# Pointwise products of a binary convolution on Trainium2: two output channels per product, depthwise sums rounded by ScalarE, norms by transposes

## The chip, the cores and the metric

The kernel runs on one core of a Trainium2 chip. The metric is the device time of one execution in microseconds (us), the median of three runs. PE is the matrix engine (TensorE), DVE the vector engine, ACT the scalar engine, POOL the GpSimd engine, SP the engine that issues most transfers.

## The reference

```python
# layer 0, for every pixel of x (16, 512, 64, 64)
g      = gn(x)                       # 32 groups of 16 channels, eps 1e-5
sim    = (g / |g|) . (dict / |dict|) # 512 dictionary rows
index  = argmax(sim);  replace = (1 - max(sim)) / 2 < 0.625
x      = x + (g if not replace else dict[index])
# layer 1
y      = depthwise3x3(sign(gn(x)), sign(w_dw))     # whole numbers, -9 to 9
z      = pointwise(sign(bn1(y)), sign(w_pw))       # 512 products of +-1, -512 to 512
x      = x + bn2(z)
```

The group norm keeps signs in layer 1 up to the mean, so there the kernel subtracts a mean only.

## The kernel before

Everything is in one program with the instructions of each engine written out by hand; semaphores tie the engines together, and nothing reorders them. An image of 4096 pixels is cut into 8 blocks of 512 pixels; channels lie as 4 chunks (`k`) of 128 partitions. The main loop counts **steps**: a block `g` has 4 steps, `t` = 0 to 3, and an image 32. There are 16 images and one image's worth of steps more for the last convolution, 544 steps.

Layer 0 in a step `t` of block `g`:

- ACT makes chunk `t` of the *next* block: `g_ring` (normalised, fp32), `g_hi` (its fp16 half), `sq_ring` (its squares), and also `g_sel` (normalised values for keeping).
- POOL makes `g_lo = g_ring - g_hi` (`low`), adds up the squares in `sq_sum` (`add_squares`: k = 1 at t = 2, k = 2 at t = 3, k = 3 at t = 1 of the next block), and at t = 0 issues four indirect transfers (`gather`) that fetch the chosen dictionary rows of the block before.
- PE makes 12 products into `sim` (PSUM, two buffers), four transposes of the fetched rows into `back` (PSUM, one buffer), at t = 3 the norms into `misc` and the spread of `kept` into `misc`.
- DVE takes maximum and index from `sim` (`top`, `where`), mixes in kept values (`keep`), adds to `X` (`residual`), takes statistics of the image after next (`chunk_stats`), and at t = 3 takes the norms (`take_norm`) and makes the choice (`choose`), which ends in `row_at`, the row numbers that `gather` waits for.

ACT and POOL are tied by two waits that matter here. `square(g, 1)`, at t = 1, overwrites a buffer and waits until `add_squares(g - 1, 3)` of the same step is done on POOL. `low(g, k)` waits for `g_hi` of the same step.

Layer 1 of the image before runs inside the same steps, a **unit** (16 rows of one channel chunk, 512 pixels of each half image packed as a + 128 b) every second step, always an even one. ACT makes signs (`halves`), POOL packs them (`plane`) and adds the bias to `X`, PE makes nine products into `dwp` (PSUM, two buffers). The sum in `dwp` is 128 times one half's value and the other half's value: DVE's `round_lower` rounds so that the small half stays in `lower`, `take_lower_off` subtracts it, and ACT takes the signs of both (`mids`). After four units PE multiplies by the pointwise signs: 8 groups of 4 products, (output chunk, half image), into `pwp` (PSUM, two buffers); DVE's `finish` scales and adds each to `X`, and SP stores and loads.

In the last 32 steps only layer 1 of the last image is left, a unit each step.

## Time and profile before

| | |
|---|---|
| median of 3 runs | 2742.99 us (2741.64 to 2746.07) |
| profiled execution | 2744.24 us, its span 2742.4 us |
| instructions | 45760 |
| PE, PEld (weight loads) busy | 2656.1 us (97%), 1412.1 us |
| DVE busy | 2472.9 us (90%) |
| ACT busy | 2101.0 us (77%) |
| POOL busy | 2194.0 us (80%) |
| granted TensorE clock | 0.999 of full speed |

The execution lasts 1.8 us longer than its span. Busy time of an engine is the time in which at least one of its instructions ran; instructions overlap a little at their ends, so that durations added up give more than the busy time.

### The profile page before, as it was taken

What the parts mean: (1) busy time and instruction counts of PE and PEld (TensorE: products, weight loads), DVE (VectorE), ACT (ScalarE), POOL (GpSimd) and SP (SyncE); (2) the same over time, 40 slices, a digit from 0 to 9 for tenths busy, and PEclk for the clock granted to TensorE, in tenths of its full rate; (3) what the DMA queues carried; (4) which work ended last, traced back from release to release, by engine and by line L of the source; (5) the groups of instructions that cost most, each with busy time, mean ns of one, the idle gap of its engine ahead of it and who ended that gap; (6) DMA issues with size and microseconds to landing.
All of it is one profiled execution on the core that took longest, in us unless ns stands there. A gap on an engine that the chain in (4) does not pass through costs nothing.

```text
span 2742.4 us, 45760 instructions
## 1 busy us (share of the span) xinstructions
PE 2656.1 (97%) x14192; PEld 1412.1 (51%) x14192; DVE 2472.9 (90%) x5575; ACT 2101.0 (77%) x3270; POOL 2194.0 (80%) x2189
## 2 busy tenths in 40 slices
PE   3989999999999999999999999999999999999989
PEld 1445555555555555555555555555555555555543
DVE  6998999899999999999989999999999989988877
ACT  5777787787878778787777778788787777878765
POOL 2878888788888888888888888887888888888865
PEclk9999999999999999999999999999999999999999
DMA  8344566556656555665665655665665665644334
GB/s 299 97 132 132 202 205 205 198 192 213 214 188 212 200 203 198 221 204 185 215 208 191 227 197 196 205 215 185 215 214 186 210 209 196 206 161 149 122 117 154
DMA packets 244676, 526.29 MB, mean 192 GB/s; under 512 B 22209, under 2 KB 22209, under 8 KB 244418
## 3 DMA queue, kind: packets, MB, share of 16 engines
q1 hardware_dynamic: 201792, 389.07, 39.8%
q0 software_dynamic: 40960, 134.25, 16.5%
q8 instruction: 116, 1.90, 0.3%
q14 instruction: 126, 1.03, 0.1%
q10 hardware_dynamic: 1682, 0.04, 0.0%
HBM read 389.06 MB, written 135.27 MB: 191 GB/s over the span
## 4 chain that ended last, share of the span: by engine, by line
PE 84%; DVE 6%; issue 3%; POOL 3%; DMA 2%; ACT 2%; SPq 0%; ACTq 0%; DVEq 0%; POOLq 0%
PE dwp L945 16%; PE pwp L957 15%; PE sim L901 14%; PE sim L903 14%; PE sim L902 14%; PE back L925 7%; PE misc L887 3%; DMA x_next<-in_x 2%; POOL rows L427 1%; DVE bn L648 1%; PE misc L914 1%; DVE X L773 1%; DVE X L751 1%; POOL g_lo L394 1%; DVE back L743 1%
## 5 line engine op out<-in xcount | busy, mean ns | idle before, releaser
L901 PE MATMUL sim<-dT_hi,g_hi 128*128 128x512 f16 x2048 | 776.1, 379 | 18.5 <-POOL g_lo L394 13.3
L903 PE MATMUL sim<-dT_hi,g_lo 128*128 128x512 f16 x2048 | 776.6, 379 | 0.0
L902 PE MATMUL sim<-dT_lo,g_hi 128*128 128x512 f16 x2048 | 776.5, 379 | 0.0
L516 ACT ACTIVATE sq_ring<-X,aff_q 128x512 f32<-128x512 f32 x512 | 411.9, 805 | 455.0 <-POOL sq_sum L387 455.0
L394 POOL TENSOR_TENSOR g_lo<-g_ring,g_hi 128x512 f16<-128x512 f32 x512 | 594.6, 1161 | 203.8 <-ACT g_hi L511 201.2
L427 POOL DMA_INDIRECT rows<-table,row_at x512 | 494.0, 965 | 254.3 <-DVE row_at L735 119.2
L945 PE MATMUL dwp<-plane,diag 128*128 128x512 bf16 x2304 | 547.3, 382 | 7.7 <-POOL plane L417 6.3
L716 DVE MAX8 tops<-sim 128x8 f32<-128x512 f32 x512 | 354.9, 693 | 149.4 <-PE sim L903 148.8
L957 PE MATMUL pwp<-mid,pw 128*128 128x512 fp8e4 x2048 | 483.8, 379 | 0.4 <-ACT mid L553 0.4
L503 ACT ACTIVATE g_ring<-X,aff_g 128x512 f32<-128x512 f32 x512 | 411.5, 804 | 79.0 <-POOL g_lo L394 77.3
L523 ACT ACTIVATE g_sel<-X,aff 128x512 f32<-128x512 f32 x512 | 411.1, 803 | 20.4 <-DVE back L743 20.0
L743 DVE COPY_PREDICATED back<-misc,g_sel 128x512 f32<-128x512 int32 x512 | 350.9, 685 | 15.7 <-PE back L925 7.0
L773 DVE SCALAR_TENSOR_TENSOR X<-pwp,bn_i,X 128x512 f32<-128x512 f32 x512 | 358.9, 739 | 6.5 <-PE pwp L957 4.2
L721 DVE FIND_INDEX8 top_at<-tops,sim 128x8 uint32<-128x512 f32 x512 | 353.3, 690 | 0.0
L945 PEld LDWEIGHTS dwp<-plane,diag 128*128 128x128 fp8e4 x2304 | 223.5, 97 | 234.8 <-POOL plane L417 7.8
L751 DVE SCALAR_TENSOR_TENSOR X<-back,X 128x512 f32<-128x512 f32 x512 | 343.8, 672 | 0.2
L901 PEld LDWEIGHTS sim<-dT_hi,g_hi 128*128 128x128 f16 x2048 | 213.1, 104 | 246.0 <-issue 21.6
L541 ACT ACTIVATE halves<-X,neg_mean 128x512 bf16<-128x512 f32 (+5 forms) x512 | 338.4, 709 | 0.0
L417 POOL TENSOR_TENSOR plane<-halves 128x512 bf16<-128x512 bf16 (+2 forms) x256 | 296.8, 1159 | 47.8 <-ACT halves L541 37.5
L648 DVE BATCH_NORM_STATS2 bn<-x_next 128x6 f32<-128x512 f32 x448 | 308.3, 688 | 23.8 <-DMA x_next<-in_x 23.2
L387 POOL TENSOR_TENSOR sq_sum<-sq_sum,sq_ring 128x512 f32<-128x512 f32 x256 | 325.4, 1271 | 1.1 <-ACT sq_ring L516 0.9
L903 PEld LDWEIGHTS sim<-dT_hi,g_lo 128*128 128x128 f16 x2048 | 200.0, 98 | 242.6 <-issue 1.0
(92 smaller groups left out, 3354.3 us busy)
## 6 DMA issues: line engine op xcount, KB each, us to landing
x_next<-in_x SPq DMA_DIRECT2D x448, 256.0 KB, 5.8
X<-in_x SPq DMA_DIRECT2D x96, 1024.0 KB, 6.8
out<-X SPq DMA_DIRECT2D x96, 1024.0 KB, 6.1
X<-in_x SPq DMA_DIRECT2D x64, 512.0 KB, 5.8
out<-X SPq DMA_DIRECT2D x64, 512.0 KB, 3.5
rows<-table,row_at POOLq DMA_INDIRECT x512, 5.6
rows<-in_L_conv_negative_dict SPq DMA_DIRECT2D x1, 1024.0 KB, 6.0
X<-in_L_conv_w_pw SPq DMA_DIRECT2D x1, 1024.0 KB, 8.9
```

What stands on the lines that cost most here:

```text
L394: pool.tensor_tensor(g_lo[:, g % 2, k], g_ring[:, k % 2], g_hi[:, g % 2, k], ALU.subtract).then_inc(lo_ok, 1)
L427: pool.indirect_dma_start(rows[:, g % 2, t, :], None, table[:, :], bass.IndirectOffsetOnAxis(row_at[:, g % 2, t:t + 1], 0)).then_inc(gathe ...
L503: a.activation(g_ring[:, k % 2], X[:, slot(g), k, px(b)], ACT.Identity, bias=aff_g[:, slot(g), 1, k:k + 1], scale=aff_g[:, slot(g), 0, k:k ...
L516: a.activation(sq_ring[:, k % 2], X[:, slot(g), k, block_px(g)], ACT.Square, bias=aff_q[:, slot(g), 1, k:k + 1], scale=aff_q[:, slot(g), 0 ...
L523: a.activation(g_sel[:, k % 2], X[:, slot(g), k, block_px(g)], ACT.Identity, bias=aff[:, slot(g), 1, k:k + 1], scale=aff[:, slot(g), 0, k: ...
L743: v.copy_predicated(back[:], misc[:].bitcast(I32), g_sel[:, k % 2]).then_inc(sel_ok, 1)
L773: v.scalar_tensor_tensor(xv, pwp[m % 2][:], bn_i[:, 1, n:n + 1], xv, ALU.mult, ALU.add).then_inc(out_ok, 1)
L901: t_.matmul(sim[t % 2][:], g_h, dT_hi[:, k], start=(k == 0), stop=False)
L902: t_.matmul(sim[t % 2][:], g_h, dT_lo[:, k], start=False, stop=False)
L903: last = t_.matmul(sim[t % 2][:], g_l, dT_hi[:, k], start=False, stop=(k == KC - 1))
L945: last = t_.matmul(dwp[i % 2][:], diag[:, k, tap], plane[:, k, dy:dy + ROWS, dx:dx + W], start=(tap == 0), stop=(tap == 8))
L957: last = t_.matmul(pwp[m % 2][:], pw[:, k, n * P:(n + 1) * P], mid[:, u % 2, k, m // KC], start=(k == 0), stop=(k == KC - 1))
```

## The change

**Pointwise products.** The weights of two output chunks are packed in one fp16 matrix, s0 + s1/1024, and the fp8 signs of 512 pixels go through it once. One group of 4 products gives A + B/1024, where A and B are whole numbers. DVE's `split_pair` rounds A out of it into `whole` (fp16, SBUF), PE subtracts `whole` from the PSUM bank by one more product with a matrix of -1 on the diagonal (`take_whole_off`), and the two `X` updates are `add_first` (from `whole`, in SBUF) and `add_second` (from `pwp`, in PSUM). Since A + B/1024 may lie on a rounding boundary, the rounding point of each output channel is worked out once at the start (`rounding_points`).

**Depthwise sums.** `round_lower` goes from DVE to ACT: a `Copy` with scale 2^-9 into fp8, whose rounding drops all but the upper half. `take_lower_off` is a multiply and subtract on DVE, one step later than before.

**Norms.** Instead of 8 products with a column of ones, PE transposes `sq_sum` (4 transposes) into all 512 columns of `misc`, and DVE's `take_norm` adds up 4 x 128 of them. `choose` has one small operation fewer. The zero row of the table moves to its end. Setup tensors are laid into `sq_sum`, `mid` and `g_sel`.

```diff
 def product_step(q, u, m):
     if q < NI - 2 or (q < NI - 1 and u < NU - 1):
-        return STEPS * (q + 1) + 9 + 2 * KC * (u + 1) + m // 2 * 2
+        return STEPS * (q + 1) + 9 + 2 * KC * (u + 1) + 2 * m
     if q < NI - 1:
-        return STEPS * NI + 8 + m // 4
-    return STEPS * NI + 9 + KC * (u + 1) + m // 2
+        return STEPS * NI + 8 + m
+    return STEPS * NI + 9 + KC * (u + 1) + m
+
+def first_add_step(q, u, m):
+    step = product_step(q, u, m)
+    return step + (3 if step < STEPS * NI + 8 and m % 2 == 0 else 1)
...
+            def round_lower(q, i):
+                act.wait_ge(dw_ok, q * CS + i + 1)
+                a.activation(lower[:, i % 2], dwp[i % 2][:], ACT.Copy, scale=UNIT,
+                             saturate=False).then_inc(lower_ok, 1)
...
+                for q, i in UNITS.get(step - 1, []):
+                    round_lower(q, i)
                 if g + 1 < BLOCKS:
                     norm_chunk(g + 1, t)
...
+            v.tensor_scalar(bn_packed[:], bn_i[:, 1, :], PACK, None, ALU.mult)
+            v.scalar_tensor_tensor(pw[:].rearrange("p k j c -> p (k j) c"), sign_pairs[:, :, 1], 1.0 / PACK,
+                                   sign_pairs[:, :, 0], ALU.mult, ALU.add)
+            v.tensor_tensor(sign_products, sign_pairs[:, :, 1], sign_pairs[:, :, 0],
+                            ALU.mult).then_inc(overlap_in, 1)
...
-                v.tensor_copy(n2[:, g % 2], misc[:, 0:NT]).then_inc(norm_used, 1)
+                v.reduce_sum(n2[:, g % 2], misc[:].rearrange("p (t c) -> p t c", t=NT), AX.X).then_inc(norm_used, 1)
...
-                v.scalar_tensor_tensor(taken[:], q_min[:], Q_FACTOR, n2[:, s], ALU.mult,
-                                       ALU.is_lt).then_inc(pick, 1)
-                dve.wait_ge(pick, 4 * g + 2)
-                v.tensor_scalar(kept[:, s], taken[:], -1.0, 1.0, ALU.mult, ALU.add).then_inc(pick, 1)
-                v.scalar_tensor_tensor(row_at[:, s], top_at[:, s, :, 0], 1.0, taken[:], ALU.add,
-                                       ALU.mult).then_inc(pick, 1)
+                v.scalar_tensor_tensor(kept[:, s], q_min[:], Q_FACTOR, n2[:, s], ALU.mult,
+                                       ALU.is_ge).then_inc(pick, 1)
+                dve.wait_ge(pick, 3 * g + 2)
+                v.scalar_tensor_tensor(row_at[:, s], kept[:, s], float(ND), top_at[:, s, :, 0], ALU.mult,
+                                       ALU.max).then_inc(pick, 1)
...
-            def round_lower(q, i):
-                dve.wait_ge(dw_ok, q * CS + i + 1)
-                at_least(dve, mid_ok, 2 * (q * CS + i - 1))
-                v.tensor_scalar(lower[:, i % 2], dwp[i % 2][:], ROUND, ROUND, ALU.add,
-                                ALU.subtract).then_inc(lower_ok, 1)
             def take_lower_off(q, i):
                 dve.wait_ge(lower_ok, q * CS + i + 1)
-                v.tensor_tensor(dwp[i % 2][:], dwp[i % 2][:], lower[:, i % 2],
-                                ALU.subtract).then_inc(upper_ok, 1)
+                v.scalar_tensor_tensor(dwp[i % 2][:], lower[:, i % 2], -1.0 / UNIT, dwp[i % 2][:], ALU.mult,
+                                       ALU.add).then_inc(upper_ok, 1)
-            def finish(q, u, m):
-                n = m % KC
-                dve.wait_ge(pw_ok, 2 * CS * q + 2 * KC * u + m + 1)
-                dve.wait_ge(bias_ok, q * CS + KC * u + n + 1)
-                xv = X[:, q % 2, n, px(u + m // KC * NU)]
-                v.scalar_tensor_tensor(xv, pwp[m % 2][:], bn_i[:, 1, n:n + 1], xv, ALU.mult,
-                                       ALU.add).then_inc(out_ok, 1)
+            def split_pair(q, u, m):
+                n, j = q * CS + KC * u + m, m % 2
+                dve.wait_ge(pw_ok, n + 1)
+                at_least(dve, first_ok, n - 1)
+                at_least(dve, rest_ok, n - 1)
+                v.tensor_scalar(whole[:, j], pwp[j][:], round_at[:, j:j + 1], round_at[:, j:j + 1], ALU.add,
+                                ALU.subtract).then_inc(whole_ok, 1)
+            def add_first(q, u, m):
+                n, k = q * CS + KC * u + m, 2 * (m % 2)
+                dve.wait_ge(whole_ok, n + 1)
+                dve.wait_ge(bias_ok, q * CS + KC * u + k + 1)
+                xv = X[:, q % 2, k, px(u + m // 2 * NU)]
+                v.scalar_tensor_tensor(xv, whole[:, m % 2], bn_i[:, 1, k:k + 1], xv, ALU.mult,
+                                       ALU.add).then_inc(first_ok, 1)
+            def add_second(q, u, m):
+                n, k = q * CS + KC * u + m, 2 * (m % 2) + 1
+                dve.wait_ge(rest_ok, n + 1)
+                dve.wait_ge(bias_ok, q * CS + KC * u + k + 1)
+                xv = X[:, q % 2, k, px(u + m // 2 * NU)]
+                v.scalar_tensor_tensor(xv, pwp[m % 2][:], bn_packed[:, k:k + 1], xv, ALU.mult,
+                                       ALU.add).then_inc(second_ok, 1)
...
-                    last = t_.matmul(misc[:, t:t + 1], sq_sum[:, g % 2, t * P:(t + 1) * P], ones[:],
-                                     start=True, stop=True)
+                    last = t_.transpose(misc[:, t * P:(t + 1) * P], sq_sum[:, g % 2, t * P:(t + 1) * P],
+                                        ident[:])
...
             def pointwise(q, u, m):
-                n = m % KC
+                n, j = q * CS + KC * u + m, m % 2
                 if m == 0:
                     pe.wait_ge(mid_ok, 2 * (q * CS + KC * (u + 1)))
-                pe.wait_ge(out_ok, 2 * CS * q + 2 * KC * u + m + 1)
+                at_least(pe, second_ok, n - 1)
                 for k in range(KC):
-                    last = t_.matmul(pwp[m % 2][:], pw[:, k, n * P:(n + 1) * P],
-                                     mid[:, u % 2, k, m // KC], start=(k == 0), stop=(k == KC - 1))
+                    last = t_.matmul(pwp[j][:], pw[:, k, j], mid[:, u % 2, k, m // 2], start=(k == 0),
+                                     stop=(k == KC - 1))
                 last.then_inc(pw_ok, 1)
+            def take_whole_off(q, u, m):
+                pe.wait_ge(whole_ok, q * CS + KC * u + m + 1)
+                t_.matmul(pwp[m % 2][:], minus16[:], whole[:, m % 2], start=False, stop=True,
+                          skip_group_check=True).then_inc(rest_ok, 1)
```

On ACT, two steps of the steady part before, an odd one and the even one behind it (L541 signs, L503 `g_ring`, L523 `g_sel`, L511 `g_hi`, L516 squares, L553 signs of the depthwise sums):

```order
L541 ACTIVATE halves<-X,neg_mean 128x448
L503 ACTIVATE g_ring<-X,aff_g 128x512 [waits lo_ok,loaded0_0]
L523 ACTIVATE g_sel<-X,aff 128x512 [waits sel_ok]
L511 ACTIVATE g_hi<-g_ring 128x512 [waits g_ok,sim_ok]
L516 ACTIVATE sq_ring<-X,aff_q 128x512 [waits acc]
L503 ACTIVATE g_ring<-X,aff_g 128x512 [waits lo_ok,loaded4_0]
L553 ACTIVATE mid<-lower,bn_b,bn_i 128x512 [waits pw_ok,lower_ok]
L553 ACTIVATE mid<-dwp,bn_b,bn_upper 128x512 [waits pw_ok,upper_ok]
```

The same place of the changed kernel:

```order
L572 ACTIVATE halves<-X,neg_mean 128x512
L582 ACTIVATE lower<-dwp 128x512 [waits dw_ok]
L534 ACTIVATE g_ring<-X,aff_g 128x512 [waits lo_ok,loaded2_0]
L554 ACTIVATE g_sel<-X,aff 128x512 [waits sel_ok]
L542 ACTIVATE g_hi<-g_ring 128x512 [waits g_ok,sim_ok]
L547 ACTIVATE sq_ring<-X,aff_q 128x512 [waits acc]
L534 ACTIVATE g_ring<-X,aff_g 128x512 [waits lo_ok,loaded6_0]
L590 ACTIVATE mid<-lower,bn_b,bn_lower 128x512 [waits pw_ok,lower_ok]
```

The rounding (L582) stands ahead of `g_ring` and `g_hi` in every odd step, and waits for the depthwise products of the even step before.

On DVE, the end of `choose` and the step t = 0 behind it, before:

```order
L735 SCALAR_TENSOR_TENSOR row_at<-top_at,taken 128x4
L648 BN_STATS bn<-x_next 128x6 [waits streamed0]
L773 SCALAR_TENSOR_TENSOR X<-pwp,bn_i,X 128x512 [waits bias_ok,pw_ok] x2
L716 MAX tops<-sim 128x8 [waits sim_ok]
L743 COPY_PREDICATED back<-misc,g_sel 128x512 [waits back_ok,gsel_ok,kept_ok]
L721 MAX_INDEX top_at<-tops,sim 128x8 [waits top_ok]
L751 SCALAR_TENSOR_TENSOR X,x_sums<-back,X 128x512 [waits sel_ok]
L648 BN_STATS bn<-x_next 128x6 [waits streamed1]
```

and in the changed kernel, for every block:

```order
L787 SCALAR_TENSOR_TENSOR row_at<-kept,top_at 128x4 [waits pick]
L701 BN_STATS bn<-x_next 128x6 [waits streamed0]
L809 SCALAR_TENSOR_TENSOR dwp<-lower,dwp 128x512 [waits lower_ok]
L818 TENSOR_SCALAR whole<-pwp,round_at 128x512 [waits rest_ok,first_ok,pw_ok]
L769 MAX tops<-sim 128x8 [waits sim_ok]
L795 COPY_PREDICATED back<-misc,g_sel 128x512 [waits back_ok,gsel_ok,kept_ok]
L774 MAX_INDEX top_at<-tops,sim 128x8 [waits top_ok]
L827 SCALAR_TENSOR_TENSOR X<-whole,bn_i,X 128x512 [waits bias_ok,whole_ok]
L803 SCALAR_TENSOR_TENSOR X,x_sums<-back,X 128x512 [waits sel_ok]
L827 SCALAR_TENSOR_TENSOR X<-whole,bn_i,X 128x512 [waits bias_ok,whole_ok]
L701 BN_STATS bn<-x_next 128x6 [waits streamed1]
```

Both `add_first` of a block (L827) come in this one step, around `residual` (L803); their 512-element inputs `whole` and `X` are both in SBUF, which no 512-element DVE instruction of the kernel before has.

## Rows read from the trace of the kernel before

**Rows 1.** The page, part 1: busy time of engines

```profile
PE 2656.1 (97%) x14192; PEld 1412.1 (51%) x14192; DVE 2472.9 (90%) x5575; ACT 2101.0 (77%) x3270; POOL 2194.0 (80%) x2189
```

**Rows 2.** Busy time in one image's stretch: PE, PEld, DVE, ACT, POOL

```profile
1000.00:1161.00 161.00, 161.00 (x869) 86.41 (x867) 150.00 (x342) 127.44 (x198) 132.75 (x133) 1.00 0.59 202
```

**Rows 3.** The instructions of L784, one in each image: duration (ns), first and last start

```profile
L784 DVE TENSOR_SCALAR neg_mean<-dwp x16: 143/144/151, 198.6 to 2665.1; 128x4 f32<-128x4 f32 x16
```

**Rows 4.** Waits, longest in total: us, times, longest

```profile
ACT sq_ring L516 <- POOL sq_sum L387: 455.0, 128, 5.0
POOL g_lo L394 <- ACT g_hi L511: 201.2, 243, 45.1
POOL rows L427 <- DVE row_at L735: 119.2, 116, 8.0
POOL rows L427 <- issue: 105.8, 348, 0.3
```

**Rows 5.** Timeline of POOL over one block: start, duration, [idle before]

```profile
1038.26 1.27 POOL L387 TENSOR_TENSOR sq_sum<-sq_sum,sq_ring 128x512 f32<-128x512 f32 x1
...
1043.82 1.16 POOL L394 TENSOR_TENSOR g_lo<-g_ring,g_hi 128x512 f16<-128x512 f32 x1 [0.95 <-ACT g_hi L511]
...
1048.26 1.16 POOL L394 TENSOR_TENSOR g_lo<-g_ring,g_hi 128x512 f16<-128x512 f32 x1 [0.84 <-ACT g_hi L511]
1049.38 1.28 POOL L417 TENSOR_TENSOR plane<-halves 128x576 bf16<-128x576 bf16 x1
1051.21 1.00 POOL L427 DMA_INDIRECT rows<-table,row_at  x1 [0.56 <-DVE row_at L735]
...
1058.33 1.27 POOL L387 TENSOR_TENSOR sq_sum<-sq_sum,sq_ring 128x512 f32<-128x512 f32 x1
```

**Rows 6.** Timeline of ACT over the same block

```profile
1039.56 0.81 ACT L516 ACTIVATE sq_ring<-X,aff_q 128x512 f32<-128x512 f32 x1 [3.15 <-POOL sq_sum L387]
...
1047.50 0.62 ACT L511 ACTIVATE g_hi<-g_ring 128x512 f16<-128x512 f32 x1
```

**Rows 7.** Groups by line and form: busy us, mean ns, idle before

```profile
L957 PE MATMUL pwp<-mid,pw 128*128 128x512 fp8e4 x2048 | 483.8, 379 | 0.4 <-ACT mid L553 0.4
...
L773 DVE SCALAR_TENSOR_TENSOR X<-pwp,bn_i,X 128x512 f32<-128x512 f32 x512 | 358.9, 739 | 6.5 <-PE pwp L957 4.2
...
L553 ACT ACTIVATE mid<-dwp,bn_b,bn_upper 128x512 fp8e4<-128x512 f32 x256 | 194.8, 761 | 15.9 <-DVE dwp L764 15.9
...
L758 DVE TENSOR_SCALAR lower<-dwp 128x512 bf16<-128x512 f32 x256 | 172.6, 674 | 20.0 <-PE dwp L945 19.9
...
L486 ACT ACTIVATE dT_hi<-sim 128x512 f16<-128x512 f32 x4 | 2.4, 597 | 6.9 <-PE sim L864 6.9
```

**Rows 8.** Instructions of two small DVE lines: min/median/max ns

```profile
L731 DVE SCALAR_TENSOR_TENSOR taken<-q_min,n x128: 161/164/1203, 67.1 to 2640.6; 128x4 f32<-128x4 f32 x128
L711 DVE COPY n<-misc x128: 143/153/164, 64.0 to 2636.5; 128x4 f32<-128x4 f32 x128
```

**Rows 9.** Timeline of DVE, beside the POOL instruction of 1049.38

```profile
1049.47 1.20 DVE L731 SCALAR_TENSOR_TENSOR taken<-q_min,n 128x4 f32<-128x4 f32 x1
```

**Rows 10.** Timeline of DVE at the start

```profile
28.65 14.33 DVE L648 BATCH_NORM_STATS2 bn<-X 128x6 f32<-128x512 f32 x24
```

**Rows 11.** The chain that ended last, near the end: start, duration

```profile
2601.25 0.44 PE back L925 x4
...
2635.65 0.79 PE misc L887 x8
...
2670.74 3.61 PE pwp L957 x16
...
2698.70 1.96 PE dwp L945 x9
2700.66 1.73 PE pwp L957 x8
...
2730.48 7.57 PE pwp L957 x32
```

More of the change, by code:

```diff
@@ L165, in conv_net @@
         halves = sb("halves", [P, 2, 2, ROWS + 1, W], BF16)
-        lower = sb("lower", [P, 2, BP], BF16)
+        lower = sb("lower", [P, 2, BP], FP8)
+        whole = sb("whole", [P, 2, BP], FP16)
         mid = sb("mid", [P, 2, KC, 2, BP], FP8)
@@ L179, in conv_net @@
         q_min = sb("q_min", [P, NT], FP32)
-        taken = sb("taken", [P, NT], FP32)
         kept = sb("kept", [P, 2, NT], BF16)
@@ L816, in _ @@
                     group_variance(p + 1)
-                for q, i in UNITS.get(step - 1, []):
-                    round_lower(q, i)
-                for q, u, m in PRODUCTS.get(step - 1, []):
-                    finish(q, u, m)
-                for q, i in UNITS.get(step - 1, []):
+                for q, i in UNITS.get(step - 2, []):
                     take_lower_off(q, i)
+                for q, u, m in SPLITS.get(step, []):
+                    split_pair(q, u, m)
+                for q, u, m in SECOND_ADDS.get(step, []):
+                    add_second(q, u, m)
                 if g < BLOCKS:
@@ L832, in _ @@
                     where(g, t)
+                for q, u, m in FIRST_ADDS.get(step, [])[:1]:
+                    add_first(q, u, m)
                 if returned(step):
                     residual(*returned(step))
+                for q, u, m in FIRST_ADDS.get(step, [])[1:]:
+                    add_first(q, u, m)
                 if after == 3:
@@ L982, in _ @@
                     pointwise(q, u, m)
+                for q, u, m in SPLITS.get(step, []):
+                    take_whole_off(q, u, m)
                 if after == 2:
```

131 lines of the change are left out of this document (84 added, 47 removed).

## The prediction

> **What bounds the kernel now.** I read the page's busy times first: PE 97%, DVE 90%, POOL 80%, ACT 77% of the span [rows 1]. Then the busy time of one image's stretch in the middle: PE 161.00 of 161 us, DVE 150.00, POOL 132.75, ACT 127.44 [rows 2]. PE has no gap at all there. L784 runs once in an image, so its first and last start give the pace: (2665.1 - 198.6) / 15 = 164.4 us an image, 20.55 us a block of four steps [rows 3]. In that unit PE works 20.55 us, DVE 150.00 / 161 x 20.55 = 19.15 us.
>
> A first look says: take work off PE, and the block falls to DVE's 19.15. The waits say otherwise. ACT waits for POOL's `sq_sum` once in each block, 455.0 us over 128 blocks, and POOL waits for ACT's `g_hi` 201.2 us, 243 times, so about twice in a block [rows 4]. Two engines that wait for each other in turn form a loop, and a loop can be full while both are idle a fifth of the time. The timeline shows one turn. POOL ends the third addition of squares at 1038.26 + 1.27 = 1039.53 [rows 5]; ACT, idle for 3.15 us, starts at 1039.56 [rows 6]. ACT then works without a gap up to `g_hi` of t = 2, for which POOL waits 0.95 us until 1043.82, and on to `g_hi` of t = 3 at 1047.50 + 0.62 = 1048.12 [rows 6], for which POOL waits 0.84 until 1048.26 [rows 5]. From there POOL works alone: `g_lo`, packing to 1050.66, four gathers, `g_lo`, packing, and the next third addition, which ends at 1058.33 + 1.27 = 1059.60 [rows 5]. One turn is 20.07 us. The only wait in it that comes from PE and DVE is that for `row_at`, 0.56 us [rows 5]; 0.30 of such a wait stays in any case, since each gather has 105.8 / 348 = 0.30 us of issue before it [rows 4]. So this loop needs 20.07 - 0.26 = 19.81 us. Over the whole run the same comes out: the wait for `row_at` is 119.2 / 116 = 1.03 us, less 0.30 is 0.73 [rows 4], and 20.55 - 0.73 = 19.82 us. The loop has 0.73 us a block less to do than PE; that is all that PE's relief can bring unless the loop itself gets shorter.
>
> **PE.** Removed in a block: 16 pointwise products; added: 8 and 2 for `take_whole_off`. Eight take 1.73 us in the chain, 0.216 each [rows 11]; 6 x 0.216 = 1.30 us. The norms went as 8 products in 0.79 us, and four transposes of the same size take 0.44 [rows 11]: 0.35 us. PE falls from 20.55 to 18.90 us a block. If PE alone set the pace, that would be 118 blocks (steps 40 to 511, those with both layers) x 1.65 = 195 us.
>
> **DVE.** In a block two roundings of 0.674 go and two `split_pair` of the same form come; four `finish` of 0.739 are replaced by two `add_first` and two `add_second`, which I price alike, with the kind of `L773` [rows 7]. `take_norm` reads 512 PSUM columns in place of 4: as a rounding does, 0.67, against 0.153 [rows 7, 8]; +0.52. `choose` loses one small operation, about -0.16 (the small ones take 0.16) [rows 8]. Sum 19.15 + 0.36 = 19.5 us, without waits of its own. It stays under the loop.
>
> **ACT and the loop.** The rounding comes to ACT, one in two steps. Nothing in the trace is just that, but L486 is close: PSUM, 512 fp32 columns, `Copy` to a narrow type with no per-channel scale, 0.597 us; the sign of the same bank with per-channel scale and bias takes 0.761 [rows 7]. The price lies between 0.5 (neighbouring instructions overlap at their ends) and 0.76; I take 0.55. What counts is where it stands: ahead of `g_ring` and `g_hi` in odd steps. At t = 1 it is free, since ACT idles some 3 us behind it [rows 6]. At t = 3 it lies between the two `g_hi`, where POOL already waits 0.84 us [rows 5], and nothing covers it. The loop grows to 19.82 + 0.55 = 20.37 us. ACT's total is no limit. The later `take_lower_off` delays the sign of the upper half by up to a step; at t = 0 ACT's idle time before the third addition covers it, at t = 2 it would lie in the loop: DVE reaches that step well before ACT as long as DVE has its 0.9 us of slack, so I put it at 0, with 0.3 as the other bound.
>
> A block thus goes from 20.55 to 20.37: 118 x 0.18 = 21 us gained.
>
> **Port.** `add_first` is the first 512-element DVE instruction with both inputs in SBUF. The trace holds small ones. `taken` (L731) reads two SBUF operands: median 0.164 us, longest 1.203, while L711, which reads PSUM, is never over 0.164 [rows 8]. The one of 1049.47 took 1.20 us, to 1050.67 [rows 9]; POOL's packing ran from 1049.38 to 1050.66 [rows 5]. So such an instruction waits out the POOL instruction that is running. The Trainium skill, "SBUF — State Buffer", section "Who interferes with whom", has the rule: a DVE instruction with two SBUF inputs contends with a GpSimd one that reads SBUF, and the second to start is blocked entirely. By that rule POOL also stands still while an `add_first` runs. What the rows give as bounds: nothing, if both fall beside the gathers, and for DVE 1.04 us each (1.203 - 0.164), for POOL 0.74 each (the length of an addition) [rows 7, 8]. In the order, they come 4 and 5.3 us behind `row_at`; POOL's gathers last 5 us from there, so both mostly meet gathers, of which no row shows that they block. I take 0 for POOL and keep the bounds.
>
> **Start and end.** Packing the weights and `sign_products` are two DVE instructions of 1024 elements ahead of the statistics, which run without a gap at 14.33 / 24 = 0.597 us for 512 [rows 10] and on which the start hangs: +2 x 1.19 = 2.4 us. In the last 32 steps PE sets the pace with 1.96 + 1.73 = 3.69 us a unit [rows 11]. PE's share becomes 1.96 + 0.86 + 0.22 = 3.04, but ACT now does rounding (waits for this unit's nine products) and then both signs of the unit before (for which the next nine wait): 1.96 + 0.60 + 2 x 0.76 = 4.1 us [rows 7, 11]. Over 12 units +5; the lumps of 16 products of the image before (3.61 us, two of them) [rows 11] are spread, about -5; the last 32 products in 7.57 us [rows 11] become four rounds product, split, subtraction, addition of some 2.3 us: +1.5. Sum of the end +1.5, with -6 and +8 as bounds.
>
> Sum: 2744.2 (the profiled execution: span 2742.4 and 1.8 around it) - 21 + 2.4 + 1.5 = 2727. The median lies 1.2 lower than that execution: 2726. The first block of each image, in which POOL waits for a mean that comes through PE and DVE, should gain a little more, some 2 us in all: **2724 us**.
>
> **Rivals.**
> 1. *The port decides; slower.* POOL has no slack in the new loop, so each block pays in full what an `add_first` holds it up. With one of the two meeting a POOL instruction that reads SBUF, 0.74 us: 20.37 + 0.74 = 21.1, 118 x 0.56 = 66 us over before, 2810. It tips over at 0.2 us a block. For it: rows 8 and 9, and DVE's slack of 0.9 us is eaten by two waits of 0.5, after which the additions fall later, beside `g_lo`. The page's rule gives this time if gathers or `g_lo` are met; the trace agrees on DVE's side. Against: the place beside the gathers. Between this and the forecast lie all smaller hold-ups, down to *no change*: 0.1 to 0.2 us a block, 2737 to 2749.
> 2. *The loop is not that stiff.* If the rounding hides in POOL's wait of t = 3 or the waits of ACT shrink with a faster PE and DVE, the loop stays at 19.82 and the gain is 118 x 0.73 = 86 us: 2662. Against: ACT has no gap between 1039.56 and 1048.12 in which it could.
> 3. *DVE becomes the bound* at 19.5 and two waits of 1.04 each, 21.6: as slow as the first. At 0.2 each it is hidden.
> 4. *PE's relief is worth its 1.65 us*: 2550. The loop excludes it.
>
> **Chances.** Forecast with its near surroundings, 2706 to 2737: 0.48. Rival 1 or 3, over 2749: 0.26. No change: 0.12. Rival 2, wholly or in part: 0.13; rival 4: 0.01. The time is the forecast's; the range goes to 2690 below (half of rival 2's way) and 2775 above (the port for about a third of an instruction a block). A measurement of this kernel can tell 0.2%, 5.5 us, from no change.
>
> **What would show it.** PE busy falls from 2656 to about 2460 us while the span hardly moves; the interval of the once-an-image line is 163.0 us in place of 164.4; POOL's wait for `g_hi` rises from 201 us by about 118 x 0.55 = 65; its wait for `row_at` is nearly the issue time alone; ACT's wait for `sq_sum` falls. `add_first` with a median well over 0.74 us, or POOL instructions longer than the 1.16 and 1.27 of now, would speak for rival 1. I am wrong if ACT starts `g_hi` of t = 3 no later after the third addition than before.

## The result: 3056 us, 11% slower

The changed kernel takes 3056.12 us (median of 4 runs, 3053.40 to 3058.56) against 2743.89 us for the kernel before (4 runs beside it). The ratio is 1.114, 95% interval 1.112 to 1.116. The forecast was 2724 us, and the range ended at 2775.

**The page after.** The first lines answer to [rows 1]; then come the chain and some of the costliest groups (line, engine, operation, output and inputs, count | busy us, mean ns | idle before, and what ended it):

```profile
PE 2562.2 (84%) x12920; PEld 1287.1 (42%) x12920; DVE 2834.4 (93%) x5455; ACT 2243.9 (73%) x3526; POOL 2253.6 (74%) x2190
...
DVE 54%; issue 22%; PE 13%; POOL 4%; ACT 4%; DMA 2%; DVEq 0%; SPq 0%; ACTq 0%; POOLq 0%
...
L993 PE MATMUL back<-ident,rows 128*128 128x128 f32 x2048 | 330.5, 286 | 327.0 <-DVE X L803 324.9
...
L827 DVE SCALAR_TENSOR_TENSOR X<-whole,bn_i,X 128x512 f32<-128x512 f16 x256 | 486.6, 1901 | 0.0
```

PE has its relief (84% of a longer span), and the chain that ended last is now DVE's. One group stands out: L827, `add_first`, takes 1901 ns in the mean. The view of that line gives least, median and longest:

```profile
L827 DVE SCALAR_TENSOR_TENSOR X<-whole,bn_i,X x256: 726/743/8127, 269.1 to 3052.1; 128x512 f32<-128x512 f16 x128
```

Of the 256, 149 take under 0.9 us, one 1.3, 80 from 2.0 to 2.4, and 26 over 7. Together they are 486.6 - 256 x 0.740 = 297 us too long, and the span grew by 3056.8 - 2742.4 = 314.

**The middle.** The once-an-image line, which answers to [rows 3], and the window that answers to [rows 2]:

```profile
L847 DVE TENSOR_SCALAR neg_mean<-dwp x16: 142/144/151, 199.9 to 2964.2; 128x4 f32<-128x4 f32 x16
```

```profile
1000.00:1161.00 161.00, 139.31 (x710) 70.21 (x709) 154.21 (x300) 121.14 (x191) 123.82 (x121) 0.97 0.56 181
```

An image takes (2964.2 - 199.9) / 15 = 184.3 us, a block 23.04 us (before 20.55). DVE is busy 154.21 / 161 x 23.04 = 22.07 us of it (22.0 over three whole images), and the forecast had 19.5.

**Waits**, to be held against [rows 4] (us in total, times, longest):

```profile
POOL g_lo L423 <- ACT g_hi L542: 464.3, 243, 46.1
PEld back L993 <- DVE X L803: 416.0, 202, 8.1
ACT mid L590 <- DVE dwp L809: 394.7, 151, 6.8
PE back L993 <- DVE X L803: 324.9, 116, 7.7
ACT sq_ring L547 <- POOL sq_sum L416: 260.8, 128, 4.2
POOL rows L456 <- DVE row_at L787: 120.5, 116, 6.1
```

PE and ACT now wait for DVE, up to 8.1 us at once, and POOL waits for ACT behind them. The granted clock follows: it stood at its lower level, 1.2 GHz, for 35 stretches of 3 to 10 us, 242 us in all (9 us in the kernel before), and one such stretch begins behind each of the 26 long additions, after PE has waited for DVE. What that adds to the time was not separated from the waits.

**Where it happens.** The timeline around a long addition, DVE's and POOL's rows (start, duration):

```profile
406.22 0.73 DVE L827 SCALAR_TENSOR_TENSOR X<-whole,bn_i,X 128x512 f32<-128x512 f16 x1
406.61 1.17 POOL L456 DMA_INDIRECT rows<-table,row_at  x1 [0.30 <-issue]
...
407.48 8.02 DVE L827 SCALAR_TENSOR_TENSOR X<-whole,bn_i,X 128x512 f32<-128x512 f16 x1
407.79 1.17 POOL L423 TENSOR_TENSOR g_lo<-g_ring,g_hi 128x512 f16<-128x512 f32 x1
408.91 1.29 POOL L446 TENSOR_TENSOR plane<-halves 128x576 bf16<-128x576 bf16 x1
410.13 1.27 POOL L416 TENSOR_TENSOR sq_sum<-sq_sum,sq_ring 128x512 f32<-128x512 f32 x1
411.37 1.15 POOL L423 TENSOR_TENSOR g_lo<-g_ring,g_hi 128x512 f16<-128x512 f32 x1
...
412.50 1.22 POOL L432 TENSOR_SCALAR X<-X,bn_b 128x1152 f32<-128x1152 f32 x1
413.70 1.25 POOL L416 TENSOR_TENSOR sq_sum<-sq_ring 128x512 f32<-128x512 f32 x1
415.43 0.68 DVE L701 BATCH_NORM_STATS2 bn<-x_next 128x6 f32<-128x512 f32 x1
```

The first addition of the pair lies beside the gathers and takes 0.73 us. The second starts at 407.48, 0.31 us before POOL's `g_lo`, and ends only at 415.50, after six POOL instructions that follow each other without a gap and keep their usual length. It doesn't wait out one instruction; it waits out the whole run. All 106 additions that took 2 us or more were recorded as starting 0.30 to 0.71 us ahead of a `g_lo`. All 26 long ones lie over this same run of six (`g_lo`, `plane`, `sq_sum`, `g_lo`, the bias, `sq_sum`), two in each of 13 images. The more frequent case has a COPY behind `g_lo`:

```profile
1466.38 2.04 DVE L827 SCALAR_TENSOR_TENSOR X<-whole,bn_i,X 128x512 f32<-128x512 f16 x1
...
1466.69 1.17 POOL L423 TENSOR_TENSOR g_lo<-g_ring,g_hi 128x512 f16<-128x512 f32 x1
1467.80 0.77 POOL L442 COPY plane<-plane 128x132 bf16<-128x132 bf16 x1
```

Here DVE gets in after one instruction, and the COPY pays: 0.77 us (294 ns in the mean before, 495 now). By the records POOL does not pause between the two: `g_lo` ends at 1467.86, the COPY starts at 1467.80, and the addition ends at 1468.42, before the COPY does.

### The profile page after: what moved, and what is told of

Read it like the earlier page. It is cut to its first block, busy times and chain, and to the rows that moved or that the text cites. A ratio compares the mean times of both kernels' runs of the same rounds, so it can differ in the third digit from the quotient of the medians.

```text
span 3056.8 us, 43514 instructions
## 1 busy us (share of the span) xinstructions
PE 2562.2 (84%) x12920; PEld 1287.1 (42%) x12920; DVE 2834.4 (93%) x5455; ACT 2243.9 (73%) x3526; POOL 2253.6 (74%) x2190
## 4 chain that ended last, share of the span: by engine, by line
DVE 54%; issue 22%; PE 13%; POOL 4%; ACT 4%; DMA 2%; DVEq 0%; SPq 0%; ACTq 0%; POOLq 0%
DVE X L803 9%; DVE bn L701 8%; DVE tops L769 6%; DVE back L795 6%; DVE X L827 6%; PE dwp L1013 5%; DVE whole L818 4%; DVE X L836 4%; DVE top_at L774 2%; DVE dwp L809 2%; PE back L993 2%; POOL rows L456 2%; DVE n L764 2%; DMA x_next<-in_x 1%; DVE kept L784 1%
## 5 line engine op out<-in xcount | busy, mean ns | idle before, releaser
L456 POOL DMA_INDIRECT rows<-table,row_at x512 | 514.1, 1004 | 239.3 <-DVE row_at L787 120.5
L1013 PE MATMUL dwp<-plane,diag 128*128 128x512 bf16 x2304 | 597.4, 408 | 25.1 <-ACT mid L590 16.0
L993 PE MATMUL back<-ident,rows 128*128 128x128 f32 x2048 | 330.5, 286 | 327.0 <-DVE X L803 324.9
L590 ACT ACTIVATE mid<-dwp,bn_b,bn_upper 128x512 fp8e4<-128x512 f32 x256 | 198.5, 775 | 398.7 <-DVE dwp L809 394.7
L827 DVE SCALAR_TENSOR_TENSOR X<-whole,bn_i,X 128x512 f32<-128x512 f16 x256 | 486.6, 1901 | 0.0
L993 PEld LDWEIGHTS back<-ident,rows 128*128 128x128 f32 x2048 | 238.8, 145 | 451.5 <-DVE X L803 416.0
L795 DVE COPY_PREDICATED back<-misc,g_sel 128x512 f32<-128x512 int32 x512 | 350.0, 684 | 45.0 <-PE back L993 42.2
L1013 PEld LDWEIGHTS dwp<-plane,diag 128*128 128x128 fp8e4 x2304 | 235.1, 103 | 290.0 <-issue 81.9
L803 DVE SCALAR_TENSOR_TENSOR X<-back,X 128x512 f32<-128x512 f32 x512 | 344.4, 673 | 0.2
L542 ACT ACTIVATE g_hi<-g_ring 128x512 f16<-128x512 f32 x512 | 316.6, 618 | 0.4
```

The source lines that it names most:

```text
L456: pool.indirect_dma_start(rows[:, g % 2, t, :], None, table[:, :], bass.IndirectOffsetOnAxis(row_at[:, g % 2, t:t + 1], 0)).then_inc(gathe ...
L795: v.copy_predicated(back[:], misc[:].bitcast(I32), g_sel[:, k % 2]).then_inc(sel_ok, 1)
L803: v.scalar_tensor_tensor(xv, back[:], 1.0, xv, ALU.mult, ALU.add, accum_out=x_sums[:, k, g % NB:g % NB + 1]).then_inc(x1_ok, 1)
L827: v.scalar_tensor_tensor(xv, whole[:, m % 2], bn_i[:, 1, k:k + 1], xv, ALU.mult, ALU.add).then_inc(first_ok, 1)
L993: last = t_.transpose(back[:, t * P:(t + 1) * P], rows[:, g % 2, t, k * P:(k + 1) * P], ident[:])
L1013: last = t_.matmul(dwp[i % 2][:], diag[:, k, tap], plane[:, k, dy:dy + ROWS, dx:dx + W], start=(tap == 0), stop=(tap == 8))
```

## The experiments

Each ratio is to the kernel before, run on the same chip in the same set; its interval of 95% stands in brackets.

### 1. Is it the operand in SBUF?

**adds_psum.** `add_first` takes an operand from PSUM, so it no longer has two in SBUF. It adds the wrong values.

```diff
-v.scalar_tensor_tensor(xv, whole[:, m % 2], bn_i[:, 1, k:k + 1], xv, ALU.mult, ALU.add)
+v.scalar_tensor_tensor(xv, misc[:], bn_i[:, 1, k:k + 1], xv, ALU.mult, ALU.add)
```

> add_first reads a PSUM bank (misc) in place of whole, so that only one of its inputs lies in SBUF; the place in the order and all else is as in the changed kernel (the added values are not those of the reference). Theory PORT (the loss is what add_first waits for POOL: 486.6 us busy less 256 x 0.74 = 297 us, against a loss of 312 us): all add_first take 0.74 us, the time falls to 2720 to 2760 us. Rival WORK (DVE simply has too much to do and the late take_lower_off and the longer norms hold up ACT and PE; the waits of add_first fill time that would be idle anyway): it stays over 2950 us.

Measured: 2813.91 us, 1.026 [1.024, 1.028]. The longest of the 256 is now 752 ns:

```profile
L827 DVE SCALAR_TENSOR_TENSOR X<-misc,bn_i,X x256: 727/742/752, 270.4 to 2812.7; 128x512 f32<-128x512 f32 x128
```

The two SBUF operands make the wait, and 242 us hang on it. But 73 us over the kernel before remain, outside the expected 2720 to 2760: there is a second cause.

### 2. Does another place help?

**adds_early.** Both additions stand at the start of a block's first step, behind `split_pair`, where POOL is at the gathers.

```diff
 for q, u, m in SPLITS.get(step, []):
     split_pair(q, u, m)
+for q, u, m in FIRST_ADDS.get(step, []):
+    add_first(q, u, m)
 for q, u, m in SECOND_ADDS.get(step, []):
     add_second(q, u, m)
```

(and the two places behind `where` and `residual` are empty).

> Both add_first of a block go to the start of their step, right behind split_pair, some 2 us behind row_at, while POOL issues its gathers. PORT, with gathers that leave the second read path free (first add_first of each pair took 0.74 us beside a gather): all take 0.74 us, the time is as in adds_psum within 1%, 2720 to 2770 us, and the ACT-POOL loop of the prediction sets the pace, 20.4 us a block. Rival GATHER (the gathers block as well, only the moment was lucky): many take 1.7 us or more, time over 2850 us. WORK: over 2950 us.

Measured: 2815.74 us, 1.027 [1.025, 1.029]. The additions take 793 ns in the mean, the longest 1764. 57 of them lie wholly inside a gather and take 0.74 us each. The place is enough: this kernel computes all that the changed one does and stands where adds_psum stands.

**adds_early_round_late.** On top of it, ACT's rounding at t = 3 comes behind `g_hi`.

```diff
 high(g + 1, t)
+if t == NT - 1:
+    for q, i in UNITS.get(step - 1, []):
+        round_lower(q, i)
 square(g + 1, t)
```

(and it no longer stands ahead of `norm_chunk` there.)

> As adds_early, and at t = 3 ACT rounds the depthwise sums behind g_hi, out of the ACT-POOL loop. LOOP (the loop sets the pace once the port is out of the way): 0.5 us a block less than adds_early, down to DVE's work of about 19.9 us: 2670 to 2710 us. Rival DVE-BOUND (DVE already sets it in adds_early): the same as adds_early within 0.3%.

Measured: 2790.99 us, 1.017 [1.016, 1.019]. So the rounding did lie in the loop: out of it, 25 us. That is far from the 2670 to 2710 expected: something else still held the kernel.

### 3. What lets the waiting addition in?

**copy_first.** The changed kernel, with a small COPY on POOL, and a wait for it, ahead of the packs of units with u = 0, which have none of their own. All 26 additions of over 7 us met such a run.

```diff
+if not u:
+    pool.tensor_copy(spare[:], halves[:, i % 2, 0, 0:2]).then_inc(spared, 1)
+    pool.wait_ge(spared, q * KC + k + 1)
```

> The changed kernel, and POOL makes a small COPY (two rows to a spare tile) and waits for it ahead of the packing of the first four units of an image too, as it does ahead of all others. In the changed kernel the add_first of just these blocks take 8 us, the others 2.0. HANDOVER (a waiting DVE instruction gets its turn only where POOL pauses, and the wait behind the COPY is such a pause): the 8 us ones become 2.0 us, 26 x 6 = 156 us less and what hung on them, 2870 to 2920 us. Rival PHASE (in these blocks the additions fall at another moment for a reason of their own, the COPY has no part in it): within 1% of 3056 us.

Measured: 2942.01 us, 1.074 [1.072, 1.076]. The longest addition is 2424 ns. One instruction more on POOL saves 114 us (at least 136 was expected). But was it the COPY, or the pause that the wait makes?

```profile
381.71 2.03 DVE L832 SCALAR_TENSOR_TENSOR X<-whole,bn_i,X 128x512 f32<-128x512 f16 x1
...
383.13 0.77 POOL L447 COPY spare<-halves 128x128 bf16<-128x128 bf16 x1
...
383.98 1.28 POOL L451 TENSOR_TENSOR plane<-halves 128x576 bf16<-128x576 bf16 x1
```

The addition ends at 383.74. The pause comes behind the COPY, from 383.90 to 383.98, too late to have let it in; `g_lo`, ahead of the COPY, ends at 383.19, and there is no pause between them.

**wait_ahead.** The pause alone:

```diff
+if not u and i and q < NI - 1:
+    g, t = (unit_step(q, i) - 1) // NT, (unit_step(q, i) - 1) % NT
+    pool.wait_ge(lo_ok, KC * (g + 1) + (t if t == 1 else t + 1))
```

> Edit: the changed kernel with one wait more on POOL, for its own g_lo just issued, ahead of each pack of a unit with u = 0 (all but the first unit of an image); no COPY. It tells what in copy_first (2942.01, 114 us under the changed kernel's 3056) let the waiting DVE instruction go. PAUSE theory (any moment in which POOL has no instruction at the port is enough, and a wait for its own result makes one): the adds of 7 to 8 us fall to 2 to 4, 2930 to 2980. COPY theory (it is the COPY, with one input, that lets DVE in): the long adds stay, 3045 to 3065.

Measured: 2935.80 us, 1.071 [1.069, 1.073]. The place of the first long addition (7.81 us in the changed kernel), now with POOL waiting for its own `g_lo`:

```profile
379.55 2.03 DVE L830 SCALAR_TENSOR_TENSOR X<-whole,bn_i,X 128x512 f32<-128x512 f16 x1
...
379.86 1.17 POOL L423 TENSOR_TENSOR g_lo<-g_ring,g_hi 128x512 f16<-128x512 f32 x1
381.17 1.55 POOL L449 TENSOR_TENSOR plane<-halves 128x576 bf16<-128x576 bf16 x1
```

POOL is idle for 0.14 us (381.03 to 381.17), and that is enough: the 7.81 us become 2.03, and the pack pays with 1.55 in place of 1.28 us. So two things let the addition in: such a pause, whatever comes behind it, and a COPY even without one. Between the six instructions of the run neither stood. A pause is not the whole rule: once, at 2975.23 of the changed kernel, an addition got in between a pack and a bias with no pause recorded (1.34 us, the bias 1.66). What makes a COPY give way and the bias of the run of six not was not tried.

### 4. The second cause

In adds_early_round_late DVE waits 69.2 us in 22 waits, longest 5.0, for the chunk of the next image whose statistics it takes; in the changed kernel it was 8.1 us. DVE's row of such a wait, and SP's rows ahead of it (of each group the start, the duration, what is transferred):

```profile
1069.93 0.69 DVE L705 BATCH_NORM_STATS2 bn<-x_next 128x6 f32<-128x512 f32 x1 [3.21 <-DMA x_next<-in_x]
```

```profile
1059.90 0.40 SPq L356 DMA_DIRECT2D out<-X  x1
1060.34 0.47 SPq L340 DMA_DIRECT2D X<-in_x  x1
1060.85 3.13 SPq L346 DMA_DIRECT2D x_next<-in_x  x2
1064.34 0.40 SPq L356 DMA_DIRECT2D out<-X  x1
1064.78 0.85 SPq L340 DMA_DIRECT2D X<-in_x  x1
```

In the last quarter of an image a store and a load of X are issued in one step, with two `x_next` behind them. DVE wanted the chunk at 1066.7 and got it at 1069.9. Three kernels, all on adds_early_round_late:

**no_next** leaves the transfers of `x_next` out but for the first two, DVE waits for those alone, and the statistics are those of old data.

```diff
-if p > 1:
+if p == 2 and n < 2:
     stream(p, n)
```

> Edit: adds_early_round_late (2790.99 us) with the x_next transfers left out but for the first two: chunk_stats of the third image on reads whatever stands in x_next, so the output isn't the reference's. TRANSFER theory (what is left over the loop of about 20 us a block is DVE waiting once an image for x_next, 69 us in 22 waits of up to 5.0): 2720 to 2740 us, the DVE wait for x_next 0, the last wait on L822 for PE's pwp (35 us) gone with it. OTHER theory (the once-an-image work of DVE, group means and spreads, or PE, sets it): 2775 to 2795, the waits move to another semaphore.

**loads_3** and **loads_5** only issue the loads of X later, by one step (`step + 3`, below) and by three (`step + 5`).

```diff
-loads = by_step((step + 2, (q + 2, b, i)) for step, (q, b, i) in ready if q + 2 < NI)
+loads = by_step((step + 3, (q + 2, b, i)) for step, (q, b, i) in ready if q + 2 < NI)
```

> Edit: adds_early_round_late with every load of X one step later (three steps behind its store's step in place of two), so that a load is no longer issued in the step of the next store. TRANSFER-BY-BUNCHING theory: x_next's late landing comes of stores and loads issued together ahead of it; apart by a step, the wait falls from 69 us to 20 to 45 and the time to 2745 to 2775. BANDWIDTH theory (the transfers together are too many in this stretch, however ordered): 2785 to 2800.

> Edit: adds_early_round_late with every load of X three steps later (five behind its store's step). BUNCHING theory: waits for x_next 0 to 30 us, 2725 to 2755, so that this kernel ends near the kernel before (2741). BANDWIDTH theory: 2785 to 2800.

Measured: no_next 2730.05 us (0.995 [0.994, 0.997]), loads_3 2733.49 (0.997 [0.996, 0.998]), loads_5 2733.43 (0.997 [0.996, 0.998]). DVE waits 15.4 and 2.6 us for `x_next` in the last two. Taking the transfers out gives only 3.4 us more than issuing the loads later (which did better than the 2745 to 2775 expected), so it was the time of issue and not the bytes, and it was worth 57.5 us (57 by the ratios, the two runs being of different sets). loads_3 is 0.3% under the kernel before, but that kernel with the same edit is too (before_loads_3, 0.997, below): the two are level.

**changed_loads_3**, the changed kernel with the same one-line edit:

> Edit: the changed kernel (3056 us) with the loads of X one step later, nothing else. ADDITIVE theory (the 57 us that the later loads gave back in adds_early_round_late are there in any version): 2995 to 3005. HIDDEN theory (the changed kernel waited for x_next only 8.1 us in all, since DVE was late anyway, so the two causes overlap): 3040 to 3057.

Measured: 3053.75 us, 1.114 [1.112, 1.115]: nothing. DVE was late there by itself, and the chunks had landed. The second cause was hidden behind the first.

**adds_early_loads_3**, both cured, the rounding where the change put it:

> Edit: both adds of the whole part at the start of the block (as adds_early, 2815.74 us) and the loads of X one step later; ACT's rounding stays where the change put it. This is the changed kernel with both surprises taken out, so it tests the step of the prediction that made the forecast: ACT-POOL loop of 20.37 us a block with the rounding in it, 2724. By the runs so far (rounding taken out of the loop is worth 25 us, 2815.7 to 2791.0; loads_3 is 2733.5): 2753 to 2763, which would put the loop step 25 to 40 us too low. If the forecast's loop holds: 2720 to 2730.

Measured: 2755.84 us, 1.005 [1.003, 1.006]. Its once-an-image line:

```profile
L847 DVE TENSOR_SCALAR neg_mean<-dwp x16: 141/143/151, 199.8 to 2655.6; 128x4 f32<-128x4 f32 x16
```

That is (2655.6 - 199.8) / 15 = 163.7 us an image; the forecast was 163.0. The middle is nearly as forecast (11 us over it in 15 images), and yet the whole is 32 us over the forecast.

### 5. The end

The last gather tells where the middle ends. Its start is the last number of these lines, of before, of adds_early_loads_3, and of tail_order (below):

```profile
L427 POOL DMA_INDIRECT rows<-table,row_at x512: 945/949/1134, 68.8 to 2645.7; - x171
```

```profile
L456 POOL DMA_INDIRECT rows<-table,row_at x512: 942/947/1513, 70.2 to 2637.4; - x171
```

```profile
L456 POOL DMA_INDIRECT rows<-table,row_at x512: 942/948/1442, 69.8 to 2591.6; - x171
```

From there to the end before takes 2742.4 - 2645.7 = 96.7 us, adds_early_loads_3 2754.5 - 2637.4 = 117.1, and the changed kernel 113.0. The difference between the first two spans, 12.1 us, is +1.4 at the start, -9.7 in the middle and +20.4 at the end.

**high_sooner** (on loads_3: ACT makes `g_hi` ahead of `g_sel`, and no longer behind it) was meant for the middle:

```diff
+if g + 1 < BLOCKS:
+    high(g + 1, t)
 if returned(step + 1):
     g_again(*returned(step + 1))
```

> Edit: adds early, rounding late, loads_3 (2733.49 us) and ACT's g_hi (high) ahead of g_sel (g_again) in every step, 0.80 us sooner, since POOL's low waits for it 208 us in 242 waits (1.29 us a block) and g_sel is wanted only in the next step. LOOP theory (ACT and POOL set the block): 0.2 to 0.6 us a block less, 2665 to 2712. DVE theory (DVE is 93% busy and sets most of what is left): 2722 to 2735.

Measured: 2710.72 us, 0.989 [0.987, 0.990]. It is 23 us faster than loads_3, which is the loop's side; the middle falls to 160.8 us an image. Its end, PE's and DVE's rows:

```profile
2689.19 0.81 DVE L823 TENSOR_SCALAR whole<-pwp,round_at 128x512 f16<-128x512 f32 x1 [2.05 <-PE pwp L1028]
2690.04 0.75 DVE L832 SCALAR_TENSOR_TENSOR X<-whole,bn_i,X 128x512 f32<-128x512 f16 x1
2690.71 0.74 DVE L841 SCALAR_TENSOR_TENSOR X<-pwp,bn_packed,X 128x512 f32<-128x512 f32 x1
...
2691.51 1.89 PE L1028 MATMUL pwp<-mid,pw 128*128 128x512 fp8e4 x4 [1.93 <-DVE X L841]
2693.19 0.63 PE L1034 MATMUL pwp<-whole,minus 128*128 128x512 f16 x1
2693.43 0.81 DVE L823 TENSOR_SCALAR whole<-pwp,round_at 128x512 f16<-128x512 f32 x1 [1.98 <-PE pwp L1028]
```

Split, first addition, second addition, product, split: one ring of 2693.43 - 2689.19 = 4.24 us a pair, in which DVE waits 2 us for the product and PE 1.9 us for the second addition. The subtraction of a pair stands behind the next product, which waits for the second addition of the pair before.

Two things in this ring are not the changed kernel's. adds_early put the first addition ahead of the second in the last 32 steps as well; in the changed kernel the second comes first, and the ring takes 3047.21 - 3044.61 = 2.60 us:

```profile
3044.61 0.81 DVE L818 TENSOR_SCALAR whole<-pwp,round_at 128x512 f16<-128x512 f32 x1 [0.47 <-PE pwp L1025]
3045.34 0.74 DVE L836 SCALAR_TENSOR_TENSOR X<-pwp,bn_packed,X 128x512 f32<-128x512 f32 x1
...
3047.21 0.81 DVE L818 TENSOR_SCALAR whole<-pwp,round_at 128x512 f16<-128x512 f32 x1 [0.47 <-PE pwp L1025]
```

And in high_sooner the granted clock fell to 0.50, 1.2 GHz, at 2685.6, after a stretch of 16 us in which PE was busy for 10.8; a product of four takes 1.89 us there and 1.03 at full clock (PEclk is the third number from the end):

```profile
2686.00:2709.00 23.00, 9.84 (x21) 2.44 (x21) 10.69 (x15) 0.00 (x0) 0.00 (x0) 0.50 0.43 162
```

The one ring of this order at full clock, just ahead, took 3.39 us. So of the 4.24, about 0.85 is the clock and 0.8 the place of the first addition.

**tail_order** turns this round in the last 32 steps: subtraction ahead of the product on PE, second addition ahead of the split on DVE.

```diff
+if g >= BLOCKS:
+    for q, u, m in SPLITS.get(step, []):
+        take_whole_off(q, u, m)
 for q, u, m in PRODUCTS.get(step, []):
     pointwise(q, u, m)
```

> Edit: high_sooner (2710.72 us) with two orders changed in the last 32 steps alone, where no block of the bank is left: PE takes the rounded half off (take_whole_off) ahead of the next product in place of behind it, and DVE makes the second addition ahead of the split. TAIL theory (the 20 us by which every version of the change takes longer from the last gather to the end, 121 us against 101, is a ring of product, split, first and second addition of 4.24 us a pair, since the subtraction stands behind the next product): the pairs at the very end take 2.6 to 3.4 us, 2696 to 2706. Rival (the tail goes by ACT's signs and rounding, 4.27 us a unit, and only that): 2708 to 2712.

Measured: 2700.55 us, 0.985 [0.984, 0.987], 10.2 us less than high_sooner (9.6 by the ratios, since the two ran in different sets). DVE's rows of one pair and the next:

```profile
2686.71 0.80 DVE L823 TENSOR_SCALAR whole<-pwp,round_at 128x512 f16<-128x512 f32 x1
2687.55 0.75 DVE L832 SCALAR_TENSOR_TENSOR X<-whole,bn_i,X 128x512 f32<-128x512 f16 x1
2688.21 0.75 DVE L841 SCALAR_TENSOR_TENSOR X<-pwp,bn_packed,X 128x512 f32<-128x512 f32 x1
2688.88 0.80 DVE L823 TENSOR_SCALAR whole<-pwp,round_at 128x512 f16<-128x512 f32 x1
```

2.17 us a pair, DVE without a gap, and the end takes 2698.8 - 2591.6 = 107.2 us. The clock stayed at full speed up to 2696.5, and a product shows it:

```profile
2687.79 1.03 PE L1032 MATMUL pwp<-mid,pw 128*128 128x512 fp8e4 x4
```

So the 10.2 us are not the order's alone: four rings ran at the lower clock in high_sooner, and 4 x 0.85 = 3.4 us is an estimate of that part. 10.5 us over the kernel before's 96.7 are left.

### 6. What the parts are worth

**norms_back** undoes one part of the change in high_sooner: the norms are products with a column of ones again, and DVE copies 4 columns.

```diff
-last = t_.transpose(misc[:, t * P:(t + 1) * P], sq_sum[:, g % 2, t * P:(t + 1) * P], ident[:])
+last = t_.matmul(misc[:, t:t + 1], sq_sum[:, g % 2, t * P:(t + 1) * P], ones[:], start=True, stop=True)
```

> Edit: high_sooner (2710.72 us) with the norms again as products with a column of ones, two PE passes each of fp32, and DVE copying 4 columns; that part of the change undone. If the transposes help through PE (122.4 us of products became 77): 2715 to 2725. If DVE, 97% busy in the middle of high_sooner, is what bounds it (a 512-column reduction of 0.69 us against a copy of 0.15 a block): 2660 to 2700. Neither in reach: within 5 us of 2711.

Measured: 2705.08 us, 0.987 [0.986, 0.989]. That is 5.6 us under high_sooner, which ran in another set; by the two ratios it is 4.9, with intervals that overlap. It lies between the outcomes that were named: undoing the transposes did not cost time, and it did not bring the 10 us and more of a kernel bound by DVE alone. Here the transposes seem to cost about 5 us: PE's time is less wanted than DVE's.

**before_high_sooner** gives the kernel before the same two cures, **before_loads_3** the first of them:

> Edit: the kernel before with both cures that don't belong to the change: loads of X one step later and g_hi ahead of g_sel. It says what two output channels per product are worth against a kernel that had the same care. By the prediction's reading (PE 161.00 of 161 us in the middle, so that a shorter ACT-POOL loop finds PE in its way): 2728 to 2738, no better than before_loads_3 (2735.02). If the loop set the pace there too: 2700 to 2720.

> Edit: the kernel before with the loads of X one step later. It says whether the spacing of the loads helps any version or only cures what the change brought. The kernel before waits for x_next 23 us in 22 waits of up to 3.5, but PE is what bounds it: 2735 to 2744 (no change to 7 us). If its waits do set the once-an-image stretch: 2718 to 2728.

Measured: 2730.75 us (0.996 [0.995, 0.998]) and 2735.02 (0.997 [0.996, 0.999]). The shorter loop brings 3 to 4 us here; the window shows why:

```profile
1000.00:1161.00 161.00, 161.00 (x866) 86.24 (x864) 148.92 (x339) 127.25 (x197) 133.92 (x132) 1.00 0.63 208
```

PE is busy for all 161 us. The relief of PE is what lets the shorter loop count: high_sooner has 2710.72 us, and tail_order, with its end mended too, 2700.55 against 2730.75 (medians of one set, on one chip). How much of this the packed channels bring by themselves was not run.

**tail_and_norms** is tail_order with norms_back:

> Edit: tail_order (2700.55 us) and norms_back (2705.08 us) together, each against high_sooner (2710.72 us). They act in different stretches (the last 32 steps; DVE's 0.5 us a block in the others), so their 10.2 and 5.6 us should add: 2693 to 2697. If both only removed the same DVE time: 2700 to 2702.

Measured: 2696.02 us, 0.983 [0.982, 0.985]. At 4.5 us under tail_order (5.8 by the ratios) it repeats the gain of norms_back, and it is the fastest version: 1.7% under the kernel before.

## Why the prediction was wrong, step by step

**Port: the step that failed.** The prediction said of [rows 9] that "such an instruction waits out the POOL instruction that is running", kept 1.04 us as the bound and took 0. Measured: 297 us over 256 additions, 1.16 us in the mean and 8.1 us at most. The reading was wrong in kind. In [rows 5] and [rows 9] the packing that held the small operation up is followed by 0.56 us in which POOL waits for `row_at`; the row can't tell "until this instruction ends" from "until POOL lets it in". Where POOL runs six instructions without a pause or a COPY, the two differ by seven microseconds. The place was misjudged too: the second addition comes at the end of the last gather, with `g_lo` right behind it. The sum closes with this term: 19.5 us of DVE a block, 2 x 1.16 of waiting and 2 x 0.13 for the split make 22.1, and the windows give 22.0 to 22.1. Rival 3, DVE as the bound, was the right mechanism: it gave 21.6 us a block for two waits of 1.04 us; DVE's busy time came to 22.0, and in the other 1 us of the block's 23.04 DVE itself stood idle, longest in total for PE (52.0 us ahead of `tops`, 42.2 ahead of `keep`, 36.5 ahead of `take_norm`). It had 0.26 of the chances together with rival 1.

**split_pair** was priced as the rounding of before, 0.674 us, and takes 0.803, with two per-channel scalars in place of constants: 0.26 us a block.

**Loop.** 163.7 us an image in adds_early_loads_3 against a forecast of 163.0, POOL's wait for `g_hi` 254.4 us (+53; forecast +65). But the parts were off and cancelled, so that the near hit is luck. The rounding was put at 0.55 us a block; moved out, it gives 2755.8 - 2733.5 = 22 us, 0.19 a block. And the loop without it, loads_3, takes (2634.9 - 200.1) / 15 / 8 = 20.29 us, where 19.82 was worked out. What else holds loads_3 wasn't isolated: high_sooner took 23 us off it, norms_back 5 more, and in the middle of high_sooner DVE is busy 155.75 us of 161, PE 153.83. One candidate is a term that the prediction put at 0, the later `take_lower_off`: ACT waits for it 66.6 us in adds_early_loads_3 and 121.2 in loads_3, against 15.9 before [rows 7]. No run moves it alone.

**PE** fell as forecast to no use: 2502 us in adds_early_loads_3 (forecast 2460). In the changed kernel it is 2562 us, at a granted clock of 0.961 in the mean against 0.999; in adds_early_loads_3, where PE waits less for DVE, the clock is 0.994. Rival 4 (2550) is far from every version.

**Transfers: a step that was missing.** No part of the prediction priced the later stores and loads. In the kernel before a store and a load of the last quarter share a step as well, and DVE waits 23.2 us for `x_next` (longest 3.5); the change issues both two steps later in the image. It cost nothing in the changed kernel and 57.5 us as soon as DVE was freed. Why two steps later are so much worse, once DVE is freed, was not tried.

**End.** Forecast +1.5 with 8 as a bound; measured +16.3 in the changed kernel and +20.4 in the cured one. Two terms were mis-sized. The units were to cost +5, 12 of them at 4.1 us in place of 3.69, and the spread lumps to give 5 back. The groups of nine depthwise products come every 4.27 us, and the last 13 intervals between them took 34.3 to 89.9 us behind the last gather, against 34.1 to 78.7 before, where three of the units had taken only 2.6: +11, and nothing given back. The last pairs were put at 2.3 us each by their parts; they take 2.6 in the changed kernel, one of them 3.45 at the lower clock. From the last group of nine to the end it is 23.1 us against 18.0, +5. In the cured kernel that stretch takes 30.4, by the order that adds_early gave it and by the clock, and in tail_order 20.3. The start was +1.4 us (forecast +2.4).

## What to carry to other kernels

A DVE instruction with both inputs in SBUF can cost as much as the longest run of POOL instructions without a pause that it meets, not only one of them. Look in the timeline for what POOL does behind it, put it beside POOL's transfers or waits, or keep one operand in PSUM. After the removal of a dominant wait, look again at what it had covered (here the transfers); an unhelpful edit on the slow kernel can be worth 2% on the cured one. And walk a software pipeline's end, queue by queue: the ring that other work hides in the middle stands bare there. A cure for the middle that is applied to the end as well can lengthen it (adds_early: 2.60 to 3.39 us a pair), and the clock that PE is granted while it waits belongs in the reading.
